# Order of VectorE's work in latent attention scores, and output banks and normalisation in latent values

**Profile.** The page is one execution under the profiler, slowest core; times in us unless marked ns, Lnnn a source line. Parts: engine busy times, 40 slices in busy tenths (PEclk is TensorE's granted clock), DMA queues, the critical chain, the costliest instruction groups (busy, mean ns, idle before and its releaser), DMA issues. The chain is left out here.

```text
span 2041.8 us, 30601 instructions
## 1 busy us (share of the span) xinstructions
PE 1791.0 (88%) x10004; PEld 1347.5 (66%) x10005; DVE 1041.4 (51%) x2165; ACT 804.2 (39%) x1439; POOL 502.5 (25%) x431
## 2 busy tenths in 40 slices
PE   5999998699999999949999999999950699999995
PEld 4777776577766667717777777777840566666663
DVE  6776774457766666664443444345239622222221
ACT  4776675444534444333322332332117033232221
POOL 4222221023333223310000000000007144444443
PEclk9999999899999999979999999999985899999998
DMA  3121122423222233463343333244026055555554
GB/s 130 73 87 67 67 102 79 136 68 109 85 92 77 81 98 87 128 197 80 96 120 83 92 103 102 75 119 111 10 77 248 26 93 93 92 94 92 92 93 66
DMA packets 105660, 194.83 MB, mean 95 GB/s; under 512 B 11024, under 2 KB 30224, under 8 KB 103184
## 3 DMA queue, kind: packets, MB, share of 16 engines
q1 hardware_dynamic: 89488, 156.51, 24.8%
q0 software_dynamic: 16128, 37.76, 10.1%
HBM read 114.02 MB, written 63.44 MB: 87 GB/s over the span
## 5 line engine op out<-in xcount | busy, mean ns | idle before, releaser
L1655 DVE TENSOR_TENSOR lv_oT<-lv_pv,lv_oT 128x512 fp32r<-128x512 f32 x128 | 88.1, 690 | 267.1 <-ACT lv_oT L1545 264.1
L1545 ACT CAST lv_oT<-lv_pv 128x512 fp32r<-128x512 f32 x128 | 75.1, 588 | 354.8 <-PE lv_pv L1807 354.8
L114 PE MATMUL lv_out<-lv_wvo,lv_oT 128*128 128x512 f32 x512 | 206.1, 402 | 8.9 <-DVE lv_x L1665 8.3
L116 PE MATMUL lv_out<-lv_wvo,lv_oT 128*128 128x512 f32 x512 | 204.7, 400 | 0.0
L115 PE MATMUL lv_out<-lv_wvo,lv_oT 128*128 128x512 f32 x512 | 204.2, 399 | 0.0
L2016 POOL DMA_INDIRECT out<-ex_y,ex_to_row x72 | 114.4, 1588 | 194.3 <-DMA out<-ex_y,ex_to_row 132.3
L1507 POOL COPY front<-lv_x 128x512 f32<-128x512 f32 x32 | 18.5, 614 | 581.3 <-DMA out<-front 501.2
L2231 DVE TENSOR_TENSOR ex_gated<-ex_gu_ps,ex_gated 128x256 f32<-128x256 f32 x72 | 30.5, 424 | 219.6 <-ACT ex_gated L2088 219.6
L2305 PE MATMUL ex_y_ps<-ex_wd,ex_aT 128*128 x288 | 136.8, 597 | 2.4 <-issue 1.7
L114 PE MATMUL ex_gu_ps<-ex_wgu,ex_hT 128*128 x288 | 120.8, 419 | 10.0 <-issue 7.0
L114 PEld LDWEIGHTS lv_out<-lv_wvo,lv_oT 128*128 128x128 f32 x512 | 98.3, 192 | 36.1 <-issue 14.9
(11 more groups left out here) (318 smaller groups left out, 4434.8 us busy)
## 6 DMA issues: line engine op xcount, KB each, us to landing
lv_probs<-probs SPq DMA_DIRECT2D x96, 256.0 KB, 3.9
ls_qr<-ls_turned SPq DMA_DIRECT2D x128, 128.0 KB, 2.4
probs<-ls_parts SPq DMA_DIRECT2D x64, 256.0 KB, 2.2
front<-in_x SPq DMA_DIRECT2D x8, 1024.0 KB, 5.0
xa_xres<-in_x SPq DMA_DIRECT2D x8, 1024.0 KB, 5.0
front<-x SPq DMA_DIRECT2D x8, 1024.0 KB, 5.7
lv_xres<-x SPq DMA_DIRECT2D x8, 1024.0 KB, 8.0
h<-front SPq DMA_DIRECT2D x8, 1024.0 KB, 4.4
```

Source lines behind the costliest of these rows:

```text
L114: nc.tensor.matmul(out, a[0], b[0], start=first, stop=False)
L116: return nc.tensor.matmul(out, a[1], b[0], start=False, stop=last)
L1545: nc.scalar.copy(oT[0][:, t % 2, :, b * S:(b + 1) * S], pv_ps[b % 2][:, :].rearrange("p (h q) -> p h q", h=NH)).then_inc(s["o_hi"], 1)
L1655: nc.vector.tensor_tensor(oT[1][part], pv_ps[b % 2][:, :].rearrange("p (h q) -> p h q", h=NH), oT[0][part].bitcast(F32), ALU.subtract).the ...
```

**Starting point.**

| what | value |
|---|---|
| time, median of 3 runs | 2041.5 us (2040.22 to 2044.63) |
| time of the profiled execution | 2043.55 us |
| span of the profile | 2041.8 us |
| TensorE matmul busy | 1791.0 us (88%) |
| VectorE busy | 1041.4 us (51%) |
| ScalarE busy | 804.2 us (39%) |
| GpSimd busy | 502.5 us (25%) |
| TensorE busy in 560 to 620 us (stage 2) | 55.84 of 60 us |
| TensorE busy in 1160 to 1220 us (stage 3) | 57.76 of 60 us |

**Reference program.**

```python
# latent attention, on xn = layernorm(x1)
norm_q  = rmsnorm(xn @ W_cq, q_scale)          # 256 wide
norm_kv = rmsnorm(xn @ W_ckv, kv_scale)        # 128 wide
q_nope, q_rope = norm_q @ W_dq_nope, rope(norm_q @ W_dq_rope)
k_nope, value  = norm_kv @ W_dk_nope, norm_kv @ W_dv
k_rope = rope(xn @ W_krope) / 16
probs  = softmax(causal([q_nope, q_rope] @ [k_nope, k_rope].T / sqrt(192)))
x2 = x1 + (probs @ value) @ W_o
# shared expert and router
h = rmsnorm(layernorm(x2)) * rms_weight
logits = h @ router_w
base = x2 + (silu(h @ sw_gate) * (h @ sw_up)) @ sw_down
```

**Change tried.** In stage 2, VectorE does the moments and statistics of the next group behind the maximum of tile 0, and each set of rotary products ahead of the softmax work that used to stand before it; the scaling of the key latents moves to ScalarE; TensorE takes its heads in parts of 3, 4, 3, 4 and 2, with the value transposes behind head 13; the sync engine issues its transfers in a matching order. In stage 3, outputs alternate between two PSUM banks, the router uses banks of the ring, and the layer norm and the RMS norm behind it share one reciprocal square root over `var * (1 + RMS_EPS) + LN_EPS * RMS_EPS`.

```diff
 # stage 2, sync engine, body
                 move(g, 0)
                 if back:
                     probs(g - 1, 1)
+                move(g, 1)
+                move(g, 2)
+                if back:
                     probs(g - 1, 2)
-                move(g, 1)
+                stores(g)
+                move(g, 3)
                 if back:
                     probs(g - 1, 3)
-                stores(g)
-                move(g, 2)
-                move(g, 3)
 # stage 2, ScalarE
+            def latent_scale(g):
+                act.wait_ge(s["c_scale"], g + 1)
+                for t in range(TG):
+                    part = craw[:, t, QR:QR + KVR]
+                    last = nc.scalar.activation(part, part, ACT.Copy, scale=rrms[:, 1, t:t + 1])
+                last.then_inc(s["c_ready"], 1)
...
-                    if h == 9:
+                    if h == 10:
+                        latent_scale(g)
+                    if h == 13:
                         act.wait_ge(s["nkv_T"], g + 1)
 # stage 2, VectorE, latents
-                for t in range(TG):
-                    part = craw[:, t, QR:QR + KVR]
-                    last = nc.vector.tensor_scalar(part, part, rrms[:, 1, t:t + 1], None, ALU.mult)
-                last.then_inc(s["c_ready"], 1)
+                dve.nop().then_inc(s["c_scale"], 1)
 # stage 2, VectorE, body
                 if back:
                     maximum(g - 1, 0)
+                if ahead:
+                    moments(g + 1)
+                    statistics(g + 1)
+                if back:
                     maximum(g - 1, 1)
                     total(g - 1, 0)
                 query_low(g, 0)
                 query_low(g, 1)
                 keys(g)
+                rotary(g, 0)
                 if back:
                     maximum(g - 1, 2)
                     turn(g - 1, 0)
                     total(g - 1, 1)
-                rotary(g, 0)
-                if back:
                     probs_low(g - 1, 0)
+                rotary(g, 1)
+                if back:
                     maximum(g - 1, 3)
                     turn(g - 1, 1)
                     total(g - 1, 2)
-                rotary(g, 1)
-                if back:
                     probs_low(g - 1, 1)
+                rotary(g, 2)
+                if back:
                     turn(g - 1, 2)
                     total(g - 1, 3)
                     probs_low(g - 1, 2)
                     turn(g - 1, 3)
                 latents(g)
-                rotary(g, 2)
+                rotary(g, 3)
                 if back:
                     probs_low(g - 1, 3)
-                if ahead:
-                    moments(g + 1)
-                    statistics(g + 1)
-                rotary(g, 3)
 # stage 2, TensorE, body
-                absorbed(g, 0, 2)
+                absorbed(g, 0, 3)
                 rope_queries(g, 1)
-                absorbed(g, 2, 6)
+                absorbed(g, 3, 7)
                 rope_queries(g, 2)
-                absorbed(g, 6, 10)
+                absorbed(g, 7, 10)
+                rope_queries(g, 3)
+                absorbed(g, 10, 14)
                 value_transposes(g)
-                rope_queries(g, 3)
-                absorbed(g, 10, NH)
+                absorbed(g, 14, NH)
 # stage 3, PSUM
-    out_ps = pb("lv_out", [P, H], F32)
-    lg_ps = pb("lv_lg", [P, H], F32)
+    out_ps = [pb(f"lv_out{i}", [P, H], F32) for i in range(2)]
+    lg_ps = ring[2 * FC - 1]
+    lgT_ps = ring[0]
 # stage 3, VectorE
-                step(nc.vector.tensor_scalar(var[:, :], mv[:, :, 1], LN_EPS, None, ALU.add))
-
-            def layer_scale(g):
+                step(nc.vector.tensor_scalar(var[:, :], mv[:, :, 1], 1.0 + RMS_EPS, LN_EPS * RMS_EPS, ALU.mult, ALU.add))
+
+            def both_scales(g):
+
                 step = chain(g, 2)
                 rsqrt(nc, step, rstd[:, :], tmp[:, :], var[:, :])
-                step(nc.vector.tensor_tensor(rvar[:, :], rstd[:, :], rstd[:, :], ALU.mult))
-                step(nc.vector.tensor_tensor(rvar[:, :], rvar[:, :], mv[:, :, 1], ALU.mult))
-                step(nc.vector.tensor_scalar(rvar[:, :], rvar[:, :], RMS_EPS, None, ALU.add))
-
-            def both_scales(g):
-
-                step = chain(g, RSQRT_STEPS + 5)
-                rsqrt(nc, step, rrms[:, :], tmp[:, :], rvar[:, :])
-                step(nc.vector.tensor_tensor(rstd[:, :], rstd[:, :], rrms[:, :], ALU.mult))
                 step(nc.vector.scalar_tensor_tensor(nbias[:, :], mv[:, :, 0], -1.0, rstd[:, :], ALU.mult, ALU.mult))
                 dve.nop().then_inc(s["stats"], 1)
...
-                    layer_scale(g)
-                elif (t, q) == (0, 2):
                     both_scales(g)
 # stage 3, TensorE
-                    if not (first(g) and t == 0):
-
-                        pe.wait_ge(s["x2"], n)
+                    if not (first(g) and t < 2):
+
+                        pe.wait_ge(s["x2"], n - 1)
...
             def router(g):
                 pe.wait_ge(s["hT_lo"], g * TG + TG)
-
-                pe.wait_ge(s["logits"], g + 1)
...
             def shared_up(g, m):
+                if m == 2 * FC - 1:
+
+                    pe.wait_ge(s["lg_sb"], g + 1)
...
             def logit_transposes(g):
                 pe.wait_ge(s["lg_sb"], g + 1)
+                pe.wait_ge(s["silu"], g * FC + 1)
...
             def shared_down(g, t):
                 pe.wait_ge(s["a_lo"], g * FC + FC)
+                if t == 0:
+
+                    pe.wait_ge(s["logits"], g + 2)
```

More of the change, by code:

```diff
@@ L734, in latent_scores @@
     names = """const_in wc_in wdq_in wrope_in nkv_out probs_out0 probs_out1 zeroed wc_hi wc_lo wrope_hi wrope_lo
-        wabs_mm wabs_hi wabs_lo moments stats xn xT_mm xT_hi xT_lo c_mm c_sq c_raw c_ready cq_T nkv_T kr_T cq_hi cq_lo
+        wabs_mm wabs_hi wabs_lo moments stats xn xT_mm xT_hi xT_lo c_mm c_sq c_raw c_scale c_ready cq_T nkv_T kr_T cq_hi cq_lo
         nkv_sb kr_sb rope_mm rope_prod rope_sb q_moved0 q_moved1 qa_mm qa_sb s_mm s_out s_masked s_max s_sub s_exp s_sum s_rec s_prob pT p_hi p_lo
@@ L1133, in body @@
                     total(g - 1, 1)
-                rotary(g, 0)
+                    probs_low(g - 1, 0)
+                rotary(g, 1)
                 if back:
-                    probs_low(g - 1, 0)
                     maximum(g - 1, 3)
@@ L1139, in body @@
                     total(g - 1, 2)
-                rotary(g, 1)
+                    probs_low(g - 1, 1)
+                rotary(g, 2)
                 if back:
-                    probs_low(g - 1, 1)
                     turn(g - 1, 2)
@@ L1329, in _ @@
                 scores(G - 1, t)
-FFN_STEPS = 2 * RSQRT_STEPS + 7
+FFN_STEPS = RSQRT_STEPS + 3
 def latent_values(nc, sb, pb, sem, d, x1_dram, probs_dram, nkv_dram, h_dram, base_dram, logits, front, carried):
@@ L1368, in latent_values @@
     tmp = sb("lv_tmp", [P, TG], F32)
-    rvar = sb("lv_rvar", [P, TG], F32)
-    rrms = sb("lv_rrms", [P, TG], F32)
     nbias = sb("lv_nb", [P, TG], F32)
@@ L1664, in add @@
                 dve.wait_ge(s["out_mm"], g * TG + t + 1)
-                nc.vector.tensor_tensor(x2[:, t, :], out_ps[:, :], xres[:, t, :], ALU.add).then_inc(s["x2"], 1)
+                nc.vector.tensor_tensor(x2[:, t, :], out_ps[t % 2][:, :], xres[:, t, :], ALU.add).then_inc(s["x2"], 1)
             def moments(g, t):
@@ L1717, in router @@
                 dst = logits[:, g * TG:(g + 1) * TG, :] if isinstance(g, int) else logits[:, bass.ds(g * TG, TG), :]
-                nc.vector.tensor_copy(dst, lg_ps[:, 0:TG * E].rearrange("p (t e) -> p t e", t=TG)).then_inc(s["logits"], 1)
+                nc.vector.tensor_copy(dst, lgT_ps[:, 0:TG * E].rearrange("p (t e) -> p t e", t=TG)).then_inc(s["logits"], 1)
             def base(g, t):
@@ L1813, in outputs @@
                     pe.wait_ge(s["o_lo"], n * BT + BT)
-                    if not (first(g) and t == 0):
-                        pe.wait_ge(s["x2"], n)
+                    if not (first(g) and t < 2):
+                        pe.wait_ge(s["x2"], n - 1)
                 for i in range(q * HP, (q + 1) * HP):
-                    last = product(nc, out_ps[:, :], both(oT, every, t % 2, i, every), both(wvo, every, i, every),
+                    last = product(nc, out_ps[t % 2][:, :], both(oT, every, t % 2, i, every), both(wvo, every, i, every),
                                    i == 0, i == NH - 1)
@@ L1847, in logit_transposes @@
                 pe.wait_ge(s["lg_sb"], g + 1)
+                pe.wait_ge(s["silu"], g * FC + 1)
                 settle(pe, s["settled_pe"])
                 for t in range(TG):
-                    last = nc.tensor.transpose(lg_ps[:, t * E:(t + 1) * E], lgT[:, t * P:(t + 1) * P], ident[0:E, 0:E])
+                    last = nc.tensor.transpose(lgT_ps[:, t * E:(t + 1) * E], lgT[:, t * P:(t + 1) * P], ident[0:E, 0:E])
                 last.then_inc(s["lgT_mm"], 1)
```

**Forecast.** The prediction took TensorE to bound stages 2 and 3 and summed 2041.5 + 40 + 27 - 28.6 - 19 - 3 = 2058 us. It forecast 2057 us, between 2034 and 2070, with chance 0.77 of slower.

**Effect.** New time over old: 1.013, so slower.

The changed kernel took 2068.97 us (median of 4 runs, 2064.11 to 2069.91) against 2041.57 us for the kernel before on the same chip: a ratio of 1.013, 95% interval 1.0117 to 1.0143, so 27.4 us slower.

The account below looks back on a forecast made before the run.

Parts of the forecast that it names:

- rotary products ahead of the softmax: Stage 2: maximum of tile 2 begins 4.15 us later, rotary keys come late, head 2 stalls 5.7 us in seven groups, 40 us.
- A second wait by the same route: Stage 2: later softmax steps and GpSimd's second rotation delay ScalarE's copy of head 5; head 9 stalls 3.8 us, 27 us in all.
- only its idle time is for sale: Stages 2 and 3: TensorE bounds both, so the change can gain only from TensorE's waits.
- 28.6 us off for the old ones: Stage 2: TensorE's waits for moved rotary queries, 16.4 us, and for rotary products, 12.2 us, should go.
- the waits for the output bank and the low latents: Stage 3: TensorE's waits of 8.3 us for the single bank and 10.7 us for low latents should go, 19 us.
- the drain: End of stage 3: the shorter chain takes perhaps 3 us more off.
- The layer norm chain in VectorE's idle time: Stage 2: VectorE's layer norm chain fits into its idle time and costs nothing.
- The strongest way to the other side: Stage 2: softmax steps catch up, the second stall doesn't arise, sum 2031 us; any faster outcome had chance 0.18.

**Why the prediction was right, and where its sum was short.**

The prediction was slower by 15.5 us (2057); measured was slower by 27.4 (2069). The direction and both new waits were right. The terms of the sum were too small on both sides, and that the forecast came so near is in part luck: 22 us of loss missing in stage 2 and 11 us of gain missing in stage 3 partly cancel. With the loss of stage 2 right and the gain as forecast, the sum would have been 2080 us and past the end of the range at 2070.

*The main cause: rotary products ahead of the softmax.* The prediction said that VectorE's maximum and turn of a tile, put behind the first rotary products, would make ScalarE late with the rotary keys and TensorE's head 2 wait 5.7 us in each of seven groups. The profile after shows 7 waits of 5.6 us, 39.3 us together. ScalarE's copies of the keys ended 4.76 us after the start of the key transposes before (651.58, 646.82) and 8.94 us after (680.70, 671.76), so 4.2 us later; 4.15 was forecast. Putting VectorE's old order of products and softmax steps back, and nothing else, took the kernel from 1.013 to 0.9745 of the time before: 0.0385 x 2041.6 = 79 us, more than the whole loss. That order is the main cause of the measured outcome. Copying the keys first on ScalarE took the wait of head 2 away, which shows the link. One condition was never taken away by itself: TensorE now issues head 2 ahead of the second rotary projections, twelve matmuls that used to stand in front of it. At 0.23 us from start to start they would cover about 2.8 us of the wait; that is an estimate, and no run kept the new product order with the old groups of heads.

*A second wait by the same route.* It was estimated at 3.8 us ahead of head 9; it measured 3.6 to 3.7. The route is there step by step in the timeline, but its blame was too narrow: with only the second products back behind the softmax, head 9 still waited 1.7 us. And the two waits are not independent. With the first taken away, head 9 waited 4.5 us and head 7 1.4 us, and the kernel got back 33 us where 57 were expected from that edit.

*What failed: a wait was counted at its length.* The prediction began with "only its idle time is for sale". Its sum had 40 + 27 us for the new waits and 28.6 us off for the old ones, which is 38 us of loss in stage 2. Measured were 60. The idle time of TensorE between the first and last score grew by 38.0 us, just as summed. The same matmuls also took 21.9 us longer (395.8 before, 417.7 after), and the sum had no term for that. The granted clock was 0.50 in the 3.3 us behind the first wait, which is the 1.2 GHz level, and 0.93 on average over the stage where it was 0.98 before. With the two waits filled by 36 repeated matmuls a group the clock was 1.00, and the kernel was 16 us faster than the change, though it had more to do. The Trainium skill, "TensorE: Matmul & The Clock Gate", section "What's actually happening", has a clock gate that passes only part of the pulses after idle time, with 1.2 and 2.4 GHz as its levels; these rows agree with it (0.50 behind the 5.62 us wait, starts 0.43 us apart and not 0.23).

*Stage 3 was undersized by the same missing term.* The prediction took off 19 us for the waits for the output bank and the low latents, and 3 us for the drain; measured were 29.1 and 4.3. Of the 29.1 us, 17.3 are idle time, less than the 19, as one wait of 2.5 us at the start of the stage stayed. The other 11.8 us are the same matmuls in less time (532.7 before, 520.8 after), with the granted clock at 0.99 where it was 0.98. The prediction also shared the gain out wrongly: 8.3 us to the single bank and 10.7 to the two-norm chain. With the banks changed alone and both reciprocal square roots kept, the stretch from first to last weighted sum took 22 us less (11.9 of idle time and 10.3 of matmul time), and the shorter chain brought 7 more. The waits for the low latents shortened with the banks alone, from 8.2 us in all to 5.8. That the clock makes the matmuls of this stage shorter was not tested by filling its waits, as it was in stage 2. The Trainium skill, "Perfetto Trace Analysis", section "Optimization Strategy" under the most-contended engine, reads one gap that repeats on the engine that should be full as a possible lack of buffers; the trace agrees: 12 waits of mostly 0.73 us went with the second bank.

*The layer norm chain in VectorE's idle time costs TensorE nothing that shows,* as was said. With it in its new place and the old product order, the waits for the moved queries (16.4 us before) came to 1.0 us, and a group took 57.07 us, 3.3 us less than before the change. VectorE itself waits for the load of the next group's tokens now, 5.5 us over six groups in the changed kernel and 4.3 us with the old product order; no TensorE wait follows it.

*The strongest way to the other side,* the second wait not arising (2031 us), did not happen.

**What to carry to other kernels.**

Before an engine's work is put in another order, list what the other in-order engines have waiting behind the steps that move back: here softmax steps that came 4 us later on VectorE stopped TensorE for 5.6 us through ScalarE copies whose own input had lain ready for about 6 us, and which only stood behind an instruction that waited for VectorE. Price a wait of the bounding engine at its length and what its clock loses behind it, and expect that removing one of two waits of the same late chain gives back only part of its length. A change made of several parts can hide a good kernel: all of this one but VectorE's order of rotary products and softmax steps was 2.5% faster than before.

**What the runs showed of the hardware.**

Waits of 5.6 and 3.65 us on TensorE were each followed by a stretch of lower clock, together 3 to 4 us a group lost (59.05 us busy, against 56.03 us before the change at a clock of 0.98 and 55.02 us in the kernel with the old product order at 1.00). The clock had begun to fall within the first wait: it was 0.83 over its last 4.7 us, in which no matmul ran. Redundant matmuls in the waits kept the clock at 1.00 over three groups and made the changed kernel faster by 0.8%. Much shorter waits had it sometimes too: in the kernel before, a 1.44 us wait in stage 3 was followed by a clock of 0.69 over 1056.5 to 1062 us, while a like one of 1.36 us at 1131 us was followed by 1.00.
